# Reordered first tiles, masks counted by chunk and blocked weight layouts in a fused layernorm, masked product and gelu kernel

### What does this kernel compute?

```python
xn = (x - mean(x)) / sqrt(var(x) + 1e-5)
attn = einsum('ds,td->st', w1, w2) * sparse_mask      # 4096 x 4096
y = gelu(einsum('bds,st->bdt', xn, attn) + b2, exact)
f = einsum('bsh,oh->bso', xn, W * mask)
out = x + y + f
```

### What does the change do?

The first tiles' work is reordered on four engines. On VectorE, f evacuations of tiles 0 to 3 come ahead of the second half of group 1's statistics, and the statistics of tiles 8 and 9 ahead of the evacuation of tile 6. ScalarE and GpSimd alternate the preparations, gelus and additions of tiles 0 to 7 in a new order; `group_second` is split in two. From tile 8 on, the terms of the first tile of each group are evacuated and added together with those of the second. The statistics products of TensorE move: group 0 behind chunk 8 of W, group 1 behind y of tile 6, group 2 from (9, 16) to (10, 0), the others 8 chunks earlier.

GpSimd loads x tiles 6 and 7 behind the first and the third mask of W instead of ahead of W, and tiles 8 to 13 straight after the masks. A mask of W counts each chunk of 512 and not each piece of 2048. Tile 0 is loaded in two halves. In DRAM, w1, w2, W and its mask are laid out so that one DMA reads one whole block.

```diff
     x_in = nc.dram_tensor("x_in", [RC, 128, D], F32, kind="ExternalInput").ap()
     xres_in = nc.dram_tensor("xres_in", [NT, TS], F32, kind="ExternalInput").ap()
-    w1_in = nc.dram_tensor("w1_in", [NB, 128, SC * 512], F32, kind="ExternalInput").ap()
...
-    w2_in = nc.dram_tensor("w2_in", [128, SC * TS], F32, kind="ExternalInput").ap()
+    w1_in = nc.dram_tensor("w1_in", [NB, NQ, 128, 2048], F32, kind="ExternalInput").ap()
+    w2_in = nc.dram_tensor("w2_in", [NQ, 128, 2048], F32, kind="ExternalInput").ap()
     b2_in = nc.dram_tensor("b2_in", [128, TS], F32, kind="ExternalInput").ap()
     sm_in = nc.dram_tensor("sm_in", [D, TS], F32, kind="ExternalInput").ap()
-    W_in = nc.dram_tensor("W_in", [128, SC * TS], F32, kind="ExternalInput").ap()
...
@@ -191,7 +192,7 @@
 
         def group_at(i, c):
             for g in range(2, NGR):
-                if (i, c) == ((9, 16) if g == 2 else (13, 8) if g == 3 else (4 * g, 24)):
+                if (i, c) == ((10, 0) if g == 2 else (13, 0) if g == 3 else (4 * g, 16)):
                     return g
             return None
 
...
@@ -219,8 +220,13 @@
                 bank_free(y_unit(i))
                 if i == EARLY:
                     t.wait_ge(sumw_ev, 1)
-                t.wait_ge(x_ld[i % XS], x_count(i))
+                if i == 0:
+                    t.wait_ge(x_half, 16)
+                else:
+                    t.wait_ge(x_ld[i % XS], x_count(i))
                 for c in range(SC):
+                    if i == 0 and c == SC // 2:
+                        t.wait_ge(x_ld[0], 16)
                     if i == 0 and c >= 28:
                         t.wait_ge(a_ev, c + 1)
                     m = t.matmul(unit_bank(y_unit(i))[:, :], xc(i, c),
@@ -295,10 +301,8 @@
                      start=True, stop=True).then_inc(small_mm, 1)
             for i in range(2, EARLY):
                 y_product(i)
-            group_product(0)
             for c in range(SC):
-                if c % 4 == 0:
-                    t.wait_ge(w_mask, c // 4 + 1)
+                t.wait_ge(w_mask, c + 1)
                 w_sum(c)
                 for i in range(EARLY):
                     if c == 0:
...
@@ -307,10 +311,12 @@
                                  WmT32[:, c, :], start=(c == 0), stop=(c == SC - 1))
                     if c == SC - 1:
                         m.then_inc(unit_mm, 1)
-                if c == 24:
-                    group_product(1)
+                if c == 8:
+                    group_product(0)
             for i in range(EARLY, RC):
                 y_product(i)
+                if i == EARLY:
+                    group_product(1)
                 f_product(i)
 
 
...
@@ -437,35 +448,47 @@
             group_first(0)
             statistics(4)
             statistics(5)
-            group_second(0)
+            group_moments(0)
+            group_scales(0)
             statistics(6)
             statistics(7)
             group_first(1)
-            group_second(1)
-            for i in range(EARLY):
+            for i in range(4):
                 f_evacuate(i)
+            group_moments(1)
+            group_scales(1)
+            f_evacuate(4)
+            f_evacuate(5)
+            statistics(8)
+            statistics(9)
             y_evacuate(6)
-            statistics(8)
+            statistics(10)
             f_evacuate(6)
             y_evacuate(7)
-            statistics(9)
+            statistics(11)
             f_evacuate(7)
-            statistics(10)
-            statistics(11)
             group_first(2)
             for i in range(8, RC):
                 j = i + 4
                 if i % 4 == 0:
+
                     if j < RC:
                         squares_sum(j)
-                    group_second(i // 4)
+                    group_moments(i // 4)
                     if j < RC:
                         x_sums(j)
+                    group_scales(i // 4)
+                elif i % 4 == 1:
+                    if j < RC:
+                        squares_sum(j)
+                    y_evacuate(i - 1)
                     y_evacuate(i)
+                    if j < RC:
+                        x_sums(j)
+                    f_evacuate(i - 1)
+                    f_evacuate(i)
                 else:
                     y_evacuate(i)
-                    if i % 4 == 1:
-                        f_evacuate(i - 1)
                     if j < RC:
                         statistics(j)
...
@@ -491,6 +515,10 @@
                 s.activation(st(g, SD), st(g, VAR), AF.Sqrt).then_inc(sd_set, 1)
 
             def prepare(i):
+                prepare_y(i)
+                prepare_w(i)
+
+            def prepare_y(i):
 
                 s.wait_ge(st_set, i // 4 + 1)
                 if i == 0:
...
@@ -545,49 +572,52 @@
             raw(3)
             square(4)
             raw(4)
+            raw(5)
             square(5)
-            raw(5)
+            root(0)
+            prepare_y(0)
+            prepare_y(1)
             square(6)
-            root(0)
-            prepare(0)
-            prepare(1)
             square(7)
+            column_sums_w()
             root(1)
-            column_sums_w()
+            gelu(0)
             prepare_w(0)
+            prepare_y(2)
+            gelu(1)
             prepare_w(1)
-            gelu(0)
-            gelu(1)
-            prepare(2)
-            prepare(3)
+            square(8)
+            prepare_y(3)
+            gelu(2)
             prepare_w(2)
+            prepare_y(4)
+            gelu(3)
             prepare_w(3)
-            gelu(2)
-            gelu(3)
-            prepare(4)
-            prepare(5)
-            square(8)
+            square(9)
+            prepare_y(5)
+            prepare_y(6)
+            gelu(4)
             prepare_w(4)
+            gelu(5)
             prepare_w(5)
-            gelu(4)
-            gelu(5)
-            prepare(6)
+            square(10)
+            prepare_y(7)
+            prepare_w(6)
             gelu(6)
-            square(9)
-            prepare(7)
+            square(11)
+            prepare_w(7)
             gelu(7)
-            square(10)
-            square(11)
             square(12)
             for i in range(8, RC):
                 if i % 4 == 0:
+                    if i + 5 < RC:
+                        square(i + 5)
                     root(i // 4)
                     prepare(i)
-                    if i + 5 < RC:
-                        square(i + 5)
-                    gelu(i)
                     prepare(i + 1)
                 else:
+                    if i % 4 == 1:
+                        gelu(i - 1)
                     gelu(i)
                     if i % 4 < 3:
                         prepare(i + 1)
...
@@ -601,7 +631,7 @@
                 if n >= 8:
                     released(n - 8)
                 g_.dma_start(out=w1r[:, (n % 8) * 2048:(n % 8 + 1) * 2048],
-                             in_=w1_in[b, :, q * 2048:(q + 1) * 2048]
+                             in_=w1_in[b, q, :, :]
                              ).then_inc(w1_ld[n % 8], 16)
 
             def released(n):
...
@@ -624,26 +654,31 @@
                 elif j >= 2:
                     released(52 + 2 * j)
                     released(53 + 2 * j)
-                g_.dma_start(out=xt(j), in_=x_in[j, :, :]).then_inc(x_ld[j % XS], 16)
+                if j == 0:
+                    g_.dma_start(out=xt(0)[:, 0:2048], in_=x_in[0, :, 0:2048]).then_inc(x_half, 16)
+                    g_.dma_start(out=xt(0)[:, 2048:D], in_=x_in[0, :, 2048:D]).then_inc(x_ld[0], 16)
+                else:
+                    g_.dma_start(out=xt(j), in_=x_in[j, :, :]).then_inc(x_ld[j % XS], 16)
 
             def w_load(q):
                 if q < 3:
                     g_.wait_ge(a_ev, 32)
                 else:
-                    g_.wait_ge(w_mask, q - 2)
+                    g_.wait_ge(w_mask, 4 * (q - 2))
                 g_.dma_start(out=fms[:, (q % 3) * 2048:(q % 3 + 1) * 2048],
-                             in_=fm_in[:, q * 2048:(q + 1) * 2048]
+                             in_=fm_in[q, :, :]
                              ).then_inc(fm_ld[q % 3], 16)
                 g_.dma_start(out=WmT[:, q * 2048:(q + 1) * 2048],
-                             in_=W_in[:, q * 2048:(q + 1) * 2048]
+                             in_=W_in[q, :, :]
                              ).then_inc(W_ld[q % 3], 16)
 
             def mask(q):
                 g_.wait_ge(W_ld[q % 3], 16 * (q // 3 + 1))
                 g_.wait_ge(fm_ld[q % 3], 16 * (q // 3 + 1))
-                w = WmT[:, q * 2048:(q + 1) * 2048]
-                g_.tensor_tensor(w, w, fms[:, (q % 3) * 2048:(q % 3 + 1) * 2048],
-                                 ALU.mult).then_inc(w_mask, 1)
+                for k in range(4):
+                    w = WmT32[:, 4 * q + k, :]
+                    at = (q % 3) * 2048 + k * 512
+                    g_.tensor_tensor(w, w, fms[:, at:at + 512], ALU.mult).then_inc(w_mask, 1)
 
```

(65 more changed lines are left out.)

### What did one profiled run look like?

How to read it: one execution, slowest core, us unless ns; L and a number is a source line. 1 busy time by engine, 2 the same in 40 slices (tenths; PEclk the granted TensorE clock), 3 DMA queues, 4 the chain that set the end, 5 groups by cost and what they waited for, 6 DMA issues and landing times.

```text
span 1222.0 us, 14265 instructions; the slowest of 8 cores (1218.6 to 1222.0 us)
## 1 busy us (share of the span) xinstructions
PE 1129.3 (92%) x5067; PEld 569.6 (47%) x5170; DVE 760.7 (62%) x540; ACT 442.7 (36%) x374; POOL 361.7 (30%) x363
## 2 busy tenths in 40 slices
PE   4779999999699909998999999999999999999998
PEld 1324444445355404554555555555555555555554
DVE  0002222129981577888979797877869797887840
ACT  0000000015324425374544536364554536364531
POOL 2101111120586403151432314041422314151422
PEclk9889999999899959998999999999999999999999
DMA  8999999999854963755738374563728374654100
GB/s 133 183 180 199 186 186 189 181 180 169 204 140 64 178 154 69 156 101 106 147 69 173 72 161 79 129 113 94 147 61 172 70 164 77 139 106 101 43 18 27
DMA packets 45430, 156.47 MB, mean 128 GB/s; under 512 B 5296, under 2 KB 5296, under 8 KB 37168
## 3 DMA queue, kind: packets, MB, share of 16 engines
q0 software_dynamic: 22032, 113.29, 54.4%
q1 hardware_dynamic: 23328, 42.26, 10.7%
HBM read 245.74 MB, written 16.78 MB: 215 GB/s over the span
## 4 chain that ended last, share of the span: by engine, by line
PE 65%; DMA 14%; DVE 12%; issue 4%; POOL 3%; ACT 2%; DVEq 0%; POOLq 0%; ACTq 0%; SPq 0%
PE ps L233 27%; PE ps L226 27%; PE ps L280 10%; DVE S L337 9%; DMA w1r<-w_in 8%; DMA out_t<-aux 3%; DMA xi<-x_in 2%; DMA aux<-xres_in 1%; ACT w1r L483 1%; POOL aux L668 1%; PE ps L306 1%; DVE Tq L363 1%; DVE R L365 1%; POOL yb L655 1%; PE ps L265 0%
## 5 line engine op out<-in xcount | busy, mean ns | idle before, releaser
L337 DVE TENSOR_REDUCE S<-w1r 128x128 f32<-128x4096 f32 x80 | 351.2, 4409 | 2.2 <-ACT w1r L483 2.2
L226 PE MATMUL ps<-Ab,w2T 128*128 128x512 bf16 x1005 | 225.1, 379 | 1.2
L233 PE MATMUL ps<-WmT,w2T 128*128 128x512 bf16 x938 | 210.5, 379 | 0.9
L280 PE MATMUL ps<-w2T,w1r 128*128 128x512 bf16 x815 | 182.0, 381 | 8.2 <-DMA w1r<-w_in 6.7
L226 PEld LDWEIGHTS ps<-Ab,w2T 128*128 128x128 bf16 x1024 | 115.9, 113 | 105.1
L323 DVE TENSOR_TENSOR Ab<-ps,aux 128x512 bf16<-128x512 f32 x32 | 20.1, 684 | 224.8 <-PE ps L280 219.5
L655 POOL TENSOR_TENSOR yb<-yb,tb 128x512 f32<-128x512 f32 x64 | 81.2, 1269 | 262.8 <-ACT tb L508 261.6
L233 PEld LDWEIGHTS ps<-WmT,w2T 128*128 128x128 bf16 x960 | 108.2, 113 | 97.9
L668 POOL TENSOR_TENSOR aux<-aux,yb 128x512 f32<-128x512 f32 x64 | 81.4, 1271 | 238.1 <-ACT yb L526 230.3
L483 ACT ACTIVATE w1r<-w2T 128x4096 f32<-128x4096 bf16 x32 | 115.9, 3623 | 75.0 <-DVE S L337 75.0
L337 DVE TENSOR_REDUCE S<-w2T 128x128 f32<-128x4096 bf16 x32 | 141.2, 4411 | 0.0
(11 more groups left out here) (62 smaller groups left out, 945.7 us busy)
## 6 DMA issues: line engine op xcount, KB each, us to landing
w1r<-w_in POOLq DMA_DIRECT2D x64, 512.0 KB, 23.5
w2T<-x_in POOLq DMA_DIRECT2D x32, 1024.0 KB, 10.8
xi<-x_in POOLq DMA_DIRECT2D x16, 1024.0 KB, 12.0
w1r<-x_in POOLq DMA_DIRECT2D x16, 1024.0 KB, 10.6
aux<-xres_in SPq DMA_DIRECT2D x64, 256.0 KB, 4.0
out_t<-aux SPq DMA_DIRECT2D x64, 256.0 KB, 6.8
aux<-sm_in SPq DMA_DIRECT2D x32, 256.0 KB, 15.7
w2T<-w_in POOLq DMA_DIRECT2D x8, 512.0 KB, 33.1
```

Of the source, the lines that this page charges most:

```text
L226: m = t.matmul(unit_bank(y_unit(i))[:, :], xc(i, c), Ab32[:, c, :], start=(c == 0), stop=(c == SC - 1))
L233: m = t.matmul(unit_bank(f_unit(i))[:, :], xc(i, c), WmT32[:, c, :], start=(c == 0), stop=(c == SC - 1))
L280: i = t.matmul(ps[(b % 2) * 4 + j][:, :], w1s[:, n % 8, dd, j * 128:(j + 1) * 128], w2T32[:, d, :], start=(d == 0), stop=(d == SC - 1))
L337: v.tensor_reduce(dst, src.rearrange("p (h k l) -> p k h l", h=8, l=4), AX.XY, ALU.add).then_inc(read, 1)
```

### How long did it take before?

| quantity | value |
|---|---|
| time, median of 3 runs | 1223.31 us (1221.89 to 1223.39) |
| profiled execution | 1223.58 us, span 1222.0 us on the slowest core |
| spans of the 8 cores | 1218.6 to 1222.0 us |
| busy share: TensorE / VectorE / ScalarE / GpSimd | 92% / 62% / 36% / 30% |
| TensorE busy in 0 to 100 us / 420 to 470 us / 720 to 820 us | 68.6 / 16.2 / 99.5 us |
| granted TensorE clock in 300 to 340 us / 420 to 470 us / 720 to 820 us | 0.87 / 0.66 / 1.00 |
| DMA rate, slices of 30.55 us from 31 to 244 us (w1) | 180 to 199 GB/s |
| DMA rate, slices from 244 to 336 us (x, then W) | 180, 169 and 204 GB/s |
| GpSimd issues the loads of x tiles 8 to 13 | from 382.8 us |
| first piece of W has landed, its mask starts | 317.0 us |

### What was predicted before the run?

After about 85 us TensorE is nearly always busy, so the end moves only with its gaps: 1223.3 - 33.7 - 5.0 - 9.2 - 2.2 - 5 + 6 = 1174 us, given as 1175, range 1165 to 1191.

### What happened to the run time?

Faster: a run takes 3.7% less time than it did.

The changed kernel takes 1177.82 us (median of 4 runs, 1176.68 to 1178.45), against 1223.35 us before (median of 4, 1221.89 to 1223.57). The ratio is 0.963, 95% interval 0.961 to 0.965: 45.5 us less. The experiments ran on other chips, on which the kernel before took 1221.21 us and 1223.38 us, so they are compared through their ratios to it. One number needs a word: in three of the four runs of the kernel with the old layouts the cores of one die or of both were held at a lower clock, so its single undisturbed time is used, and of its trace a core outside that die.

What follows compares the result with a forecast made beforehand.

Steps and rivals of the forecast that it cites:

- The long wait and its 33.7 us: TensorE's gap before the statistics product of tiles 8 to 11: most of its 33.7 us goes, VectorE ready near 424 us.
- half clock: TensorE's slower matmuls after a long gap: about 2.5 us come back behind the 33.7 us gap, as much after W's.
- The wait for W: TensorE's wait for the first masked piece of W: all 9.2 us go, as W comes 10 to 12 us earlier.
- the two small waits: Two smaller TensorE waits at the line of the statistics products, 5.0 us in all, should go with the 33.7 us gap.
- The half load of tile 0: TensorE's 2.2 us wait for tile 0 goes, because that tile is loaded in halves.
- The blocked layouts: Contiguous DRAM blocks count as nothing: x, already read so, moves no faster, and 25.9 us of waiting for w1 stay.
- The new waits: 6 us of added waits set against the gain, as the chain for tile 8's scales is short of slack.
- The way to the slower side: Holding back each group's first-tile terms makes TensorE wait some 4 us in each of 14 groups: 1230 us; slower 0.05.

### Why was the prediction right?

**The main cause.** Most of the gain comes from filling idle time of VectorE, which sits ahead of TensorE's longest wait. With the order of tiles 0 to 7 on VectorE, ScalarE and GpSimd put back, one early read-out of a bank and all the rest of the change kept, the kernel took 1207.75 us, 30 of the 45.5 us lost, and TensorE waited 28.8 us at the statistics product of tiles 8 to 11, with VectorE idle 31.3 and 8.5 us before. With that order kept, and W, x tiles 6 and 7 and the statistics products at their old places, it took 1197.0 us: 26.4 us of gain. The two figures differ: what a part is worth depends on which others are in place. Whether the earlier loads of tiles 8 to 13 or VectorE's own sequence does more within that order was not tried apart; the trace of the first of the two runs shows both, 15.9 of the 31.3 us before tile 8 had landed and 10.7 us in which it was squared and only its place held it back.

**The long wait and its 33.7 us, right.** The prediction put the statistics ready at 424 us and TensorE at their product at 422 us. They were ready at 424.5 us, and TensorE took the product at 425.8 us without waiting. The lead over the kernel before grows there by 36.1 us: 33.7 us of wait, 2.2 us of half clock, for which 2.5 us had been set, and 0.2 us for the product, which now comes later. The mechanism is the predicted one: VectorE's idle time ahead of the wait is filled.

**Luck in the meeting point.** The two times agree better than their reasons. The prediction does not say how it comes to 424 us; VectorE's idle times (32.4 and 7.2 us) off 458.7 us give 419.1. It had tiles 8 and 9 loaded about 10 us earlier, and GpSimd issued the load of tile 8 24.5 us earlier. Before and after:

```profile
382.76 1.14 POOL L627 DMA_DIRECT2D xi<-x_in  x2
...
358.27 1.14 POOL L661 DMA_DIRECT2D xi<-x_in  x2 [7.65 <-PE ps L310]
```

Where that load was issued only 3.6 us earlier than before (the run of 1197.0 us), the statistics were ready at 440.0 us and TensorE waited 8.4 us. And TensorE came 3.8 us later than predicted, for new small waits on its way: at 422 us it would have waited 2.5 us.

**The wait for W, right as a term.** Predicted were 9.2 us of wait and 2.5 us of half clock, 11.7 us. The lead grows by 8.5 us up to the first chunk of W, where a wait of 0.8 us is left, and by 3.2 us behind it: 2.7 us of half clock and 0.4 us for the smaller of the two small waits, which lay there. But it isn't all net: with x tiles 6 and 7 loaded ahead of W again TensorE waited 7.6 us there, and the time rose by only 5.8 us. VectorE's chain of statistics does not move with W, and a TensorE that comes earlier waits for it.

**The half load of tile 0, about right.** 2.2 us were predicted and 2.7 us found. 0.5 us of it comes from ahead of the tile. A new wait of 1.5 us for tile 1 is made up by half clock: the 63 matmuls behind the old wait took 15.66 us, where 62 take 13.98 elsewhere.

**The blocked layouts, right.** The prediction counted them as nothing, since x, already in whole blocks, moves no faster than w1. With the old layouts the kernel took 1175.85 us, beside a value of 1175.9 us for the change on that chip by its ratio. The Trainium skill (DMA: Bandwidth & Descriptors, Latency and other measured facts) tells of copies that lose rate when partitions lie a large power of two apart in HBM: 207 GB/s at 512 KiB, 164 at 2 MiB, 103 at 4 and 8 MiB. Here w1's rows lay 64 KiB apart, and w1 moved at 180 to 199 GB/s before and 181 to 195 GB/s after; no run here has the wide pitches.

**The new waits, too small and in the wrong place.** This is the term that missed: 6 us were set for them, put down to the scales of tile 8. That wait is 0.5 us. The lead falls by 4.8 us at the product of tiles 4 to 7 and by 5.3 us up to tile 14, 4.6 us of it at the product of tiles 12 to 15: waits of 2.1, 0.6 and 2.7 us and the half clock behind them. These are products at which TensorE now comes ahead of VectorE. The wait at the product of tiles 4 to 7 has a cause that the prediction did not look at: in the new order ScalarE prepares tiles 0 and 1 ahead of squaring tile 6, VectorE stands idle 6.3 us for that square, and the group is ready at 367.7 us. With the old order put back VectorE does not wait there, and the group was ready at 359.3 us. Against these losses the larger of the two small waits (4.6 us) gave back 6.5 us, again by half clock; the two had been counted at 5.0. The traces' sum is 46.9 us of span, and the measured medians differ by 45.5 us; the prediction had 49 us.

**The way to the slower side did not come.** From tile 18 to the end the lead stays at 46.9 us, so holding the terms of each group's first tile back costs TensorE nothing.

**The clock.** Behind the 33.7 us in which TensorE stood still the matmuls took nearly twice as long: 0.40 us each for 14 of them, against 0.22 us. The granted clock was 0.50 over 440 to 458 us, with TensorE idle, and 1.00 again over 464 to 470 us: the 1.2 and the 2.4 GHz level. After waits of 2.1 us (and 0.6 us just behind it) and of 2.7 us, 1.7 us each were lost too; after waits of 1.5 us (tile 1) and 0.5 us, nothing. The Trainium skill (TensorE: Matmul & The Clock Gate, What's actually happening) names the same two levels and no third; these matmul times agree.

### What carries over to other kernels?

When TensorE waits long for another engine, follow that engine backwards: its idle time ahead of the wait is what a new order can win, and the wait moves with the latest of the chains and not with the sum of the gaps. Compute for both sides when they would come to the meeting point, and put the meeting point where the slower one is just ready. Taking away an earlier gap hands part of its worth to the next wait, so read such terms together; and a gap can hide another right behind it, as the mask of W hid the read-out of a bank.

### What did the runs show that I had not expected?

Putting one read-out of a PSUM bank behind ScalarE's square of tile 5 cost 13.5 us of TensorE wait and raised the time from 1207.75 us (ratio 0.987) to 1220.7 us (ratio 0.999).

A VectorE operation of 4 elements per partition can take nearly 5 us, and once took 13.7, while GpSimd masks W. In the changed kernel's timeline, VectorE and GpSimd:

```profile
333.74 0.18 DVE L418 RECIPROCAL stt<-stt 128x4 f32<-128x4 f32 x1 [0.40 <-ACT stt L515]
...
334.02 4.87 DVE L420 TENSOR_TENSOR stt<-stt 128x4 f32<-128x4 f32 x1
...
334.37 4.49 POOL L681 TENSOR_TENSOR WmT<-WmT,aux 128x512 bf16<-128x512 bf16 x4
```

The same operation takes 0.16 us at 372.5 us, when no mask runs. Here it ends at 338.89 us, with the fourth mask at 338.86. The cut into four masks gave VectorE no opening between them. In the run with only the product of tiles 8 to 11 put back, GpSimd on core 2 found more pieces of W landed and made twelve masks in a row:

```profile
330.38 13.74 DVE L420 TENSOR_TENSOR stt<-stt 128x4 f32<-128x4 f32 x1
...
330.73 13.37 POOL L681 TENSOR_TENSOR WmT<-WmT,aux 128x512 bf16<-128x512 bf16 x12
```

That core ended at 1184.6 us, the other seven at 1176.3 to 1179.2, and the run took 1186.11 us, where the three others of this kernel took 1180.96 to 1181.22. The hold is not new with the change: before, with masks of 2048 columns, the same operation took 4.47 us beside one mask of 4.09. The Trainium skill (SBUF — State Buffer, SBUF: two separate sides) says that a VectorE operation with two SBUF inputs and a GpSimd operation that reads SBUF exclude each other for the whole instruction, and that whichever starts first goes first. The trace agrees on the exclusion. It differs in two points: the block lasted over four and over twelve of GpSimd's instructions, and by the recorded starts VectorE's began 0.35 us ahead of the first mask and was still the one held; the four masks took the usual 4.5 us.
